# A transformer block on one core: weights handed over transposed, and a head that begins with the V units

**Trace summary.** One profiled execution on the slowest core, in us unless ns is written; L12 is line 12 of the kernel. 1 busy time (PEld: TensorE's weight loads), 2 busy tenths in 40 slices (PEclk: granted clock), 3 DMA queues, 4 the chain that ended last, 5 costly groups with the idle time before them and its releaser, 6 DMA issues.

```text
span 1704.0 us, 47154 instructions
## 1 busy us (share of the span) xinstructions
PE 1652.5 (97%) x15366; PEld 1213.2 (71%) x15377; DVE 1257.1 (74%) x3907; ACT 1086.8 (64%) x2955; POOL 280.1 (16%) x467
## 2 busy tenths in 40 slices
PE   7999999999999999999999999999999999997698
PEld 6677777777777777777777777777777777764454
DVE  5677777777777777777777777777777777677577
ACT  2566666666666666666666666666666666664497
POOL 1111111111211111111211111111211111111100
PEclk9999999999999999999999999999999999998799
DMA  5000101010100101010110101010010101012396
GB/s 173 26 27 26 51 14 51 27 45 20 51 26 26 45 22 51 26 39 26 40 38 27 39 28 51 26 39 26 27 51 26 40 27 51 21 44 75 109 378 249
DMA packets 48666, 93.09 MB, mean 55 GB/s; under 512 B 4512, under 2 KB 4512, under 8 KB 48416
## 3 DMA queue, kind: packets, MB, share of 16 engines
q1 hardware_dynamic: 48416, 89.93, 15.4%
HBM read 56.37 MB, written 33.55 MB: 53 GB/s over the span
## 4 chain that ended last, share of the span: by engine, by line
PE 95%; issue 2%; DVE 1%; DMA 1%; ACT 1%; POOL 0%; DVEq 0%; POOLq 0%; SPq 0%; ACTq 0%
PE bank L977 21%; PE bank L894 14%; PE bank L896 14%; PE bank L895 14%; PE bank L964 12%; PE bank L994 11%; PE bank L1066 3%; PE bank L981 2%; PE bank L919 2%; PE bank L1063 1%; PE bank L1056 1%; DMA probs<-in_L_attn_wk_dram 0%; PE bank L887 0%; ACT probs L551 0%; DMA probs<-in_L_attn_wq_dram 0%
## 5 line engine op out<-in xcount | busy, mean ns | idle before, releaser
L551 ACT ACTIVATE probs<-probs,neg_max 128x384 f32<-128x384 f32 (+1 forms) x1024 | 609.9, 599 | 15.9 <-DVE neg_max L744 15.8
L744 DVE CUSTOM_DVE_ANT_0 probs<-bank,mask 128x384 f32<-128x384 f32 (+1 forms) x1024 | 510.8, 536 | 119.2 <-PE bank L964 116.8
L544 ACT COPY probs_t<-bank 128x384 f32<-128x384 f32 (+1 forms) x512 | 238.3, 465 | 451.5 <-PE bank L977 445.8
L977 PEld LDWEIGHTS bank<-ident,probs 128*128 128x128 f32 x2944 | 332.4, 141 | 166.4 <-issue 126.8
L977 PE MATMUL bank<-ident,probs 128*128 128x128 f32 x2944 | 422.9, 278 | 6.4 <-DVE probs_t L730 3.1
L730 DVE COPY probs_t<-bank 128x384 f32<-128x384 f32 (+2 forms) x512 | 312.0, 609 | 79.5 <-PE bank L981 79.1
L470 POOL COPY spread<-inv_sum 128x128 f32<-128x128 f32 x256 | 74.5, 291 | 1165.6 <-DVE inv_sum L734 1121.5
L964 PE MATMUL bank<-keys_t,queries_t 32*128 32x384 f32 (+2 forms) x2304 | 233.0, 483 | 0.8 <-DVE v L644 0.8
L994 PE MATMUL bank<-probs_t,v 128*32 128x128 f32 x5888 | 215.1, 278 | 13.1 <-issue 7.4
L994 PEld LDWEIGHTS bank<-probs_t,v 128*32 128x32 f32 x5888 | 146.4, 110 | 104.5 <-issue 95.8
L551 ACT ACTIVATION_READ_ACCUMULATOR probs<-probs,neg_max 128x1 f32 x1024 | 195.1, 190 | 0.0
(11 more groups left out here) (114 smaller groups left out, 2278.8 us busy)
## 6 DMA issues: line engine op xcount, KB each, us to landing
x_in<-in_L_attn_x_dram SPq DMA_DIRECT2D x16, 1024.0 KB, 5.5
x_res<-in_L_attn_x_dram SPq DMA_DIRECT2D x64, 256.0 KB, 2.7
out_dram<-x_res SPq DMA_DIRECT2D x64, 256.0 KB, 2.0
out_dram<-v SPq DMA_DIRECT2D x32, 512.0 KB, 5.9
x_early<-out_dram SPq DMA_DIRECT2D x24, 512.0 KB, 5.1
keys_t<-out_dram SPq DMA_DIRECT2D x8, 512.0 KB, 6.0
probs<-in_L_attn_wk_dram SPq DMA_DIRECT2D x1, 1024.0 KB, 8.1
probs_t<-in_L_attn_wv_dram SPq DMA_DIRECT2D x1, 1024.0 KB, 10.6
```

The lines of the kernel that those rows point to most:

```text
L544: nc.scalar.copy(probs_t[:, parity, h * WIN + keys[0] * P:h * WIN + keys[1] * P], t_bank[0][:, keys[0] * P:keys[1] * P]).then_inc(out_even, 1)
L551: nc.scalar.activation(probs[:, j, cols], probs[:, j, cols], ACT.Exp, bias=neg_max[:, j:j + 1], scale=-1.0, accum_out=row_sum[:, j:j + 1]) ...
L744: nc.vector.tensor_tensor_reduce(out=probs[:, j, cols], in0=scores[h][:, cols], in1=mask[:, cols], scale=-SCALE, scalar=FAR, op0=ALU.add, ...
L977: last = nc.tensor.transpose(t_bank[h % 2][:, j * P:(j + 1) * P], probs[:, parity * HG + h, j * P:(j + 1) * P], ident[:, :])
```

**Timings so far.**

- median of three runs: 1705.06 us (1703.74 to 1706.88)
- the profiled execution: 1705.82 us, span 1704.0 us
- TensorE (PE) busy: 1652.5 us, 97% of the span
- VectorE (DVE) busy: 1257.1 us, 74%
- ScalarE (ACT) busy: 1086.8 us, 64%
- GpSimd (POOL) busy: 280.1 us, 16%
- the chain that ended last: PE 95%, issue 2%, DVE 1%, DMA 1%, ACT 1%

**Reference program.**

```python
h = layernorm(x)
q, k, v = h @ wq.T + bq, h @ wk.T + bk, h @ wv.T + bv
p = softmax(q @ k.T * scale + window_bias)          # per head, |i - j| <= 128
x = x + (p @ v) @ wo.T + bo
h = layernorm(x)
w_scale = mean(abs(weight))
q_weight = sign(weight) * (abs(weight) > 0.5 * w_scale)
i_scale = max(abs(h)) / 127.0
q_input = clip(round(h / i_scale), -128, 127)
x = x + (q_input @ q_weight.T) * w_scale * i_scale + bias
```

**Modification.** The host hands over the four attention weights and the ffn weight transposed, and the query and key biases as four columns. The weights are split straight from where they were loaded in SBUF, with no transpose on TensorE. The head's order becomes X0, first half of V0, X1, second half of V0, X2, V1, X3, V2, V3, K0 to K3, Q0, Q1. x comes by blocks and wv by four pieces, each with a semaphore of its own. GpSimd makes the low parts of two pieces of wv and of all of wo, VectorE the others. The W units of the last step go; VectorE makes the ternary weight from SBUF at the end of slots 9, 11, 12 and 13, where before it did so early in the slot after each.

```diff
-HEAD = ["wk", "wv", "X0", "X1", "X2", "X3", "wq", "K0", "K1", "K2", "K3", "Q0", "Q1", "wo", "V0", "V1", "V2", "V3"]
-HEAD_START = [name for name in HEAD if name[0] != "w"]
-WEIGHTS = [name[1] for name in HEAD if name[0] == "w"]
-
-LAST_PLAN = {9: "W0", 11: "W1", 12: "W2", 13: "W3"}
+HEAD = ["X0", "V0 early", "X1", "V0 late", "X2", "V1", "X3", "V2", "V3", "K0", "K1", "K2", "K3", "Q0", "Q1"]
+HEAD_START = [name for name in HEAD if not name.endswith("early")]
+HEAD_X_DONE = HEAD_START.index("X3") + 1
+
+WEIGHTS = "vkqo"
+BY_POOL = [("v", 2), ("v", 3), ("o", 0), ("o", 1), ("o", 2), ("o", 3)]
+BY_VECTOR = [(m, t) for m in WEIGHTS for t in range(KT) if (m, t) not in BY_POOL]
+
+TERNARY_SLOTS = {9: 0, 11: 1, 12: 2, 13: 3}
...
-        stage = [probs[:, :, :].rearrange("p a b -> p (a b)")[:, 0:KT * D].rearrange("p (t n) -> p t n", t=KT),
-                 probs_t[:, :, :].rearrange("p a b -> p (a b)")[:, 0:KT * D].rearrange("p (t n) -> p t n", t=KT)]
+        def stage_in(tile):
+            return tile.rearrange("p (t n) -> p t n", t=KT)
+
+        stage_v = stage_in(probs[:, :, :].rearrange("p a b -> p (a b)")[:, 0:KT * D])
+        stage = {"v": stage_v, "k": stage_in(probs_t[:, :, :].rearrange("p a b -> p (a b)")[:, 0:KT * D]),
+                 "q": x1_early[:, 0:KT, :], "o": stage_v}
...
-            load_x(0)
-            for i, m in enumerate(WEIGHTS):
-                if i >= 2:
-                    sp.wait_ge(w_turned, KT * (i - 1))
-                sp.dma_start(stage[i % 2], weights[m].rearrange("(t p) n -> p t n", p=P)).then_inc(w_loaded[i % 2], 16)
...
+            for i in range(CB):
+                sp.dma_start(x_in[:, i, :], x_blocks[:, i, :]).then_inc(x_first[i] if i < CB - 1 else x_loaded, 16)
+            wv_rows = wv.rearrange("(t p) n -> p t n", p=P)
+            for t in range(KT):
+                sp.dma_start(stage["v"][:, t, :], wv_rows[:, t, :]).then_inc(wv_loaded[t], 16)
+            sp.dma_start(bias_v[:, :], bv.partition_broadcast(P)).then_inc(bv_loaded, 16)
+            for m in "kq":
+                sp.dma_start(stage[m], weights[m].rearrange("(t p) n -> p t n", p=P)).then_inc(w_loaded[m], 16)
...
+            def split_rest(m, t):
+                pool.wait_ge(w_high, WEIGHTS.index(m) * KT + t + 1)
+                nc.gpsimd.tensor_tensor(w_lo[m][:, t, :], stage[m][:, t, :], w_hi[m][:, t, :].bitcast(F32),
+                                        ALU.subtract).then_inc(w_split_pool, 1)
...
+            def high(m, t):
+                if m == "v":
+                    act.wait_ge(wv_loaded[t], 16)
+                else:
+                    act.wait_ge(w_loaded[m], 16)
+                nc.scalar.copy(w_hi[m][:, t, :], stage[m][:, t, :]).then_inc(w_high, 1)
+
+            for name in ("v0", "v1", "X0", "v2", "v3", "X1", "X2", "k0", "k1", "k2", "k3", "X3", "q0", "q1", "q2", "q3",
+                         "o0", "o1", "o2", "o3"):
                 if name[0] == "X":
-                    head_x(int(name[1:]), u, head_bank[u % 4])
-                u += 1
+                    u = HEAD_START.index(name)
+                    head_x(int(name[1]), u, head_bank[u % 4])
+                else:
+                    high(name[0], int(name[1]))
...
+            def make_ternary(i):
+
+                if i == 0:
+                    dve.wait_ge(w_scale, 3)
+                nc.vector.tensor_scalar(ternary[:, i, :], wf_stage[:, i, :], small[:, 3:4], None, ALU.is_lt).then_inc(w_below, 1)
+                dve.wait_ge(w_below, i + 1)
+                nc.vector.scalar_tensor_tensor(out=ternary[:, i, :], in0=wf_stage[:, i, :], scalar=small[:, 2:3],
+                                               in1=ternary[:, i, :], op0=ALU.is_gt,
+                                               op1=ALU.subtract).then_inc(w_ternary, 1)
...
+            def rest(m, t):
+                dve.wait_ge(w_high, WEIGHTS.index(m) * KT + t + 1)
+                nc.vector.tensor_tensor(w_lo[m][:, t, :], stage[m][:, t, :], w_hi[m][:, t, :].bitcast(F32),
+                                        ALU.subtract).then_inc(w_split, 1)
...
+            dve.wait_ge(rstd_done, 1)
+            norm(0, 0)
+            rest("v", 0)
+            rest("v", 1)
+            head_rest(0)
+            dve.wait_ge(rstd_done, 2)
+            for i in range(1, CB):
+                norm(i, 0)
+            head_rest(1)
+            head_finish("V", 0)
+            head_rest(2)
+            for t in range(KT):
+                rest("k", t)
+            head_finish("V", 1)
+            head_rest(3)
+            head_finish("V", 2)
+            for t in range(KT):
+                rest("q", t)
+            head_finish("V", 3)
+            for i in range(KT):
+                head_finish("K", i)
...
-            def turn_weight(first_r):
-
-                for r in range(first_r, first_r + KT):
-                    i, t = r // KT, r % KT
-                    if t == 0:
-                        pe.wait_ge(w_loaded[i % 2], 16 * (i // 2 + 1))
-                    pe.wait_ge(w_split, count(r - 3))
-                    for o in range(KT):
-                        last = nc.tensor.transpose(scores[r % 4][:, o * P:(o + 1) * P],
-                                                   stage[i % 2][:, o, t * P:(t + 1) * P], ident[:, :])
-                    last.then_inc(w_turned, 1)
...
-                for o in part:
-                    last = nc.tensor.transpose(pj[:, o * P:(o + 1) * P], wf_stage[:, o, i * P:(i + 1) * P], ident[:, :])
-                return last
...
+            u = 0
             for name in HEAD:
+                kind, i = name[0], int(name[1])
+                bank = head_bank[u % 4]
+                if not name.endswith("late"):
+                    pe.wait_ge(unit_free, count(u - 3))
+                if kind == "X":
+                    pe.wait_ge(normed, i + 1)
+                    last = turn_x(i, bank)
+                elif name == "V0 early":
+                    bank = head_bank[(u + 1) % 4]
+                    pe.wait_ge(unit_free, HEAD_START.index("X0") + 1)
+                    for t in EARLY:
+                        await_split("v", t)
+                        unit("V", 0, range(t, t + 1), bank)
                     continue
+                elif name == "V0 late":
+                    for t in LATE:
+                        await_split("v", t)
+                        last = unit("V", 0, range(t, t + 1), bank)
                 else:
+                    if kind == "V":
+                        pe.wait_ge(unit_free, HEAD_START.index(f"X{i}") + 1)
+                    elif i == 0:
+                        pe.wait_ge(unit_free, HEAD_X_DONE)
+                        await_split(kind.lower(), KT - 1)
+                    last = unit(kind, i, WHOLE, bank)
                 last.then_inc(unit_done, 1)
                 u += 1
+            await_split("o", KT - 1)
...
+_TURNED = ("L0_attn_wq", "L0_attn_wk", "L0_attn_wv", "L0_attn_wo", "L0_ffn_weight")
+_BY_COLUMN = ("L0_attn_bq", "L0_attn_bk")
...
-        a = _np.ascontiguousarray(inputs[name])
+        a = _np.asarray(inputs[name])
+        if name in _TURNED:
+            a = a.T
+        elif name in _BY_COLUMN:
+            a = a.reshape(GROUPS, P).T
```

More of the change, by code:

```diff
@@ L78, in step_units @@
             out.append((s, kind, i))
-        if last and s in LAST_PLAN:
-            out.append((s, "W", int(LAST_PLAN[s][1:])))
     return out
@@ L160, in preln_block_kernel @@
         head_bank = [banks[7], banks[6], banks[5], banks[4]]
-        w_loaded = [sem(f"w_loaded{i}") for i in range(2)]
+        wv_loaded = [sem(f"wv_loaded{t}") for t in range(KT)]
+        w_loaded = {m: sem(f"w_loaded_{m}") for m in "kqo"}
+        bv_loaded = sem("bv_loaded")
         b_loaded = sem("b_loaded")
@@ L166, in preln_block_kernel @@
         consts = sem("consts")
-        w_turned = sem("w_turned")
         w_high = sem("w_high")
         w_split = sem("w_split")
+        w_split_pool = sem("w_split_pool")
         wf_loaded = sem("wf_loaded")
@@ L173, in preln_block_kernel @@
         w_below = sem("w_below")
+        w_ternary = sem("w_ternary")
+        x_first = [sem(f"x_first{i}") for i in range(CB - 1)]
         x_loaded = sem("x_loaded")
@@ L269, in preln_block_kernel @@
         END = (0, 2)
-        stage = [probs[:, :, :].rearrange("p a b -> p (a b)")[:, 0:KT * D].rearrange("p (t n) -> p t n", t=KT),
-                 probs_t[:, :, :].rearrange("p a b -> p (a b)")[:, 0:KT * D].rearrange("p (t n) -> p t n", t=KT)]
+        def stage_in(tile):
[3 more added lines that the diff above has]
+                 "q": x1_early[:, 0:KT, :], "o": stage_v}
         weights = {"q": wq, "k": wk, "v": wv, "o": wo}
-        NW = len(weights)
         wf_stage = x_in
@@ L318, in load_res @@
                 sp.dma_start(x_res[:, parity, :], x_blocks[:, bass.ds(b, 1), :]).then_inc(res_loaded[parity], 16)
-            load_x(0)
-            for i, m in enumerate(WEIGHTS):
-                if i >= 2:
```

(111 more changed lines are left out.)

9 lines of the change are left out of this document (removed).

**Effect.** New time over old: 1.0019, so close to no change.

The kernel after takes 1708.85 us (median of 12 runs, 1704.35 to 1710.22) beside 1705.24 us of the kernel before: a ratio of 1.0019, 95% interval [1.0012, 1.0027]. Timed again beside the experiments it took 1705.77 beside 1705.7 us, 1.0006 [0.9994, 1.0017]. So it is slower by 0.2% or equal, where 9.8 us less were forecast. The execution in the profile is the fastest of the twelve, 1704.35 us; that of the kernel before took 1705.82 us.

The account below looks back on a forecast made before the run. TensorE was taken to set the head's end, and waits between engines to bound the last step's stretch. 8.3 us from the head and 1.5 from the last step sum to 9.8 us less: 1695.3 us, range 1692.0 to 1699.0.

Parts of the forecast that it names:

- all steps between the head and the last step shift as they are: Between head and last step: every step keeps its length and only starts earlier; no gain or loss was counted there.
- The head, 8.3 us less forecast: Head: without weight transposes and with V0 started early it ends at 40.5 instead of 49.84; 9.3 us less, 8.3 after stalls.
- four blocks of statistics and a normalisation: Head, VectorE: starting at about 3.5 us, with statistics at 0.9 us, these end near 7.7 us.
- V0 opened: Head: four slow transposes at 0.23 us, a copy (0.6) and two subtractions (0.7 each) open V0 at about 10.1 us.
- its early half and X1: Head, TensorE: V0's early half is six matmuls taking 2.6 us while slow, then X1 takes 0.9 us.
- V0's late half: Head, TensorE: takes 1.4 us and ends near 14.8 us; GpSimd's two pieces of wv may delay it.
- the 1 us allowed for stalls: Head: allowance for GpSimd's pieces of wv delaying V0's late half and other stalls, cutting 9.3 us to 8.3.
- The last step, 1.5 us less forecast: Last step: 16 ffn weight transposes, 3.4 us of TensorE, go; waits between engines bound that stretch, so 1.5 us was counted.
- The first comparison of the ternary weight: Last step: the comparisons stay, the first pass perhaps shorter than 737 ns when it reads SBUF.
- The strongest way to the other side: Last step and head: clock falls some 20 us with fewer matmuls, V0's pieces leave it slow; about 10 us back, 1706 us.

Follow-up runs that it names:

- the unrolled trace: The kernel after with its loop over steps 2 to 13 written out, so that no engine jumps there; 1692.82 us, 0.9919 of the kernel before.

**Why the prediction was wrong.**

Forecast were 9.8 us less, 1695.3 us; measured were 3.6 us more, 1708.85 beside 1705.24 us. The main cause is none of the terms of the sum but the sentence that all steps between the head and the last step shift as they are. Where the loop's code lies in its blocks of instructions was put at nothing, without a reason. The steps don't shift so: with the weight transposes gone, TensorE's instruction stream ahead of the loop over steps 2 to 13 is 129 instructions shorter, and the loop's first instruction came to lie some 20 instructions ahead of the end of a block of 256 (126 packets of 16 KB came for 32248 instructions in the unrolled trace). At each of the two jumps back to the loop's top TensorE then waited twice, at the second jump 1.96 and 2.29 us with 8 matmuls between them, where it had waited once (1.54 us), and its granted clock fell to half behind it (0.50 from 1008 to 1014 us). The two jumps gave back 3.4 and 4.8 us, 8.2 of the 8.5 us by which the head was ahead. With the loop's first instruction moved back to the 109th place (slot) of a block, where it had lain before, the new kernel took 1698.2 us; the old kernel with its loop moved to slot 236, where the new one's lies, took 1715.79 us. The runs agree with a wait at a block's end: the second stall moved 60 instructions further into the body, 56 of them weight loads and matmuls, when the loop's top was put 60 slots earlier, and a 16 KB packet of instructions was still on its way when each second stall of the kernel after began. The profile itself names nothing that ends these waits; that the place of the loop makes them is shown, that they are fetches is read from these two facts.

Point by point:

- The head, 8.3 us less forecast: right. It was ahead by 8.5 us when ScalarE read the first row sum of step 0. The prices held too: four blocks of statistics and a normalisation ended at 7.7 us, V0 opened at 10.37 (10.1 forecast), its early half and X1 ran at about half speed (products 0.43 us apart, 0.23 from 15 us on; the four transposes of X1 took 1.05 us, those of X2 0.60), and the last product ended at 41.26 instead of 49.84. V0's late half ended at 15.84 us where 14.8 was forecast (the terms given add up to 15.0, not 14.8); the 1 us allowed for stalls covered it. About 2.75 us of the 8.5 come from loading x and wv by pieces (with whole loads the lead was that much smaller, in one trace; the same head varies by 1 us between traces). With K first instead of V first, and no transposes either, only 1.4 us of lead were left; part of that loss was my order of VectorE's work, so what the missing transposes bring by themselves was not isolated, but V's early start on one block of x is a large part of the gain.
- The last step, 1.5 us less forecast for handing over the ffn weight transposed: wrong. The first comparison of the ternary weight did fall from 737 to 474 ns and the 16 transposes went, but this part alone in the old kernel took 1.0008 [0.9998, 1.0018] of its time. The prediction had seen that waits between engines bound that stretch, and still counted 1.5 us; the runs fit transposes that stood in those waits. Put back into the new kernel with its loop written out they cost nothing either, 1692.63 beside 1694.49 us, with a higher clock in the step.
- The strongest way to the other side that was named, a fall of the clock in the last step and a slow start of V0, gives 1706 us. That it is near the result is chance: when the last step began, all but 0.35 us of the lead was already gone, and V0's slow start was in the sum.
- Not settled: the new kernel's times spread over some 6 us (9 when timed again), and over all kernels traced the last step alone takes from 88.2 to 92.9 us, with the clock falling there at different times. I did not find what sets that. So of the 13.4 us between the change forecast (9.8 us less) and the one measured (3.6 us more) 8.2 are the jumps and 1.5 the last step's term; the rest, some 4 us, isn't assigned to a part of the change. The profile is of the fastest execution, and of the slower ones only one was traced, 1707.35 us: its jumps cost as much, and 2.8 of its 3 us more lay in the last step. Timed a second time the new kernel was level, 1705.77 beside 1705.7 us, and there this rest is near zero.

**What to carry to other kernels.**

When a change alters the number of instructions ahead of a long loop, the place of the loop's top in its block of instructions moves, and here each jump back lost 3.4 to 4.9 us by that, of which no line of the diff speaks; look for a second wait that no semaphore ends a few instructions behind the jump, and compare two kernels with the loop's place held or the loop written out. With few rounds, try the loop written out: the new kernel then took 1692.82 us, 0.9919 [0.9906, 0.9933] of the kernel before (1694.49 us when timed again), and the old one 1699.43. Follow a gain by one mark per step through both traces: a constant lead that drops at two places tells more than any share of busy time.

**What was not expected of the hardware.**

A hinted jump that is not taken cost more here than the hint saved against a loop at a good place in its block. With a hint to every engine, at the loop's top, of where its end will jump, 0.8 us were left of the stall at each jump, and the new kernel was 3.2 us further ahead at step 13 than with the loop at slot 109; but 2.6 us were waited at the loop's end, and 6.4 us of lead went there.

VectorE was slower where GpSimd subtracted beside it. VectorE's groups of the new head (us busy, mean ns of one):

```profile
L721 DVE TENSOR_TENSOR wq_lo<-x_early,wq_hi 128x512 fp32r<-128x512 f32 x4 | 6.8, 1768 | 0.0
...
L649 DVE TENSOR_SCALAR x_in<-x_in,ln_stat,ln_rstd 128x512 f32<-128x512 f32 x5 | 4.8, 989 | 0.0
...
L721 DVE TENSOR_TENSOR wk_lo<-probs_t,wk_hi 128x512 fp32r<-128x512 f32 x4 | 2.5, 684 | 0.0
```

The subtraction for wq took 1768 ns while GpSimd made wo's low parts, and 684 ns for wk while GpSimd was idle. GpSimd's own subtraction took 1629 ns there against 1266 in the last step of the old kernel. The normalisations, the second row, were slower too: three took 3.73 us beside GpSimd's subtractions for wv, and four took 1.91 us in the old head without them; with wv's low parts on VectorE their mean was 534 ns. What the two engines share there was not shown. None of it lay on TensorE's path in this head: from 10.37 to 41.26 us its chain is TensorE alone.
